# A fused state-space and expert layer on one core: y is normalised by ScalarE inside the scan, and the product of slot tables reads its operand contiguously

**Trace summary.** The page is one execution under the profiler, slowest core; times in us unless marked ns, Lnnn a source line. Parts: engine busy times, 40 slices in busy tenths (PEclk is TensorE's granted clock), DMA queues, the critical chain, the costliest instruction groups (busy, mean ns, idle before and its releaser), DMA issues.

```text
span 861.4 us, 16566 instructions
## 1 busy us (share of the span) xinstructions
PE 776.0 (90%) x5996; PEld 690.6 (80%) x5997; DVE 702.4 (82%) x863; ACT 613.2 (71%) x1085; POOL 526.1 (61%) x341
## 2 busy tenths in 40 slices
PE   1899769899989999989999899998988999999990
PEld 0333338799989899988999899997856999999990
DVE  4786999799999899998999999999774555555554
ACT  1566998989999899998999999964322444443422
POOL 6030006899989999979999799992002444444420
PEclk9999979999999999999999999999986999999995
DMA  3323026676786876867858788776630111111106
GB/s 80 83 104 81 7 47 187 135 186 192 185 262 173 206 220 166 233 197 168 242 147 209 210 211 229 176 191 209 211 111 24 46 43 42 43 46 45 42 19 228
DMA packets 86612, 121.33 MB, mean 141 GB/s; under 512 B 47368, under 2 KB 60216, under 8 KB 86552
## 3 DMA queue, kind: packets, MB, share of 16 engines
q1 hardware_dynamic: 75896, 91.59, 35.8%
q0 software_dynamic: 8352, 27.07, 15.2%
q10 hardware_dynamic: 2304, 1.87, 0.6%
HBM read 98.47 MB, written 22.04 MB: 140 GB/s over the span
## 4 chain that ended last, share of the span: by engine, by line
PE 42%; DVE 20%; ACT 19%; POOL 11%; issue 5%; DMA 2%; DVEq 0%; ACTq 0%; SPq 0%; POOLq 0%
PE ps L1557 11%; DVE arena L922 9%; PE ps L1910 9%; ACT arena L1375 8%; POOL arena L669 8%; PE ps L1893 6%; ACT arena L1342 6%; PE ps L1706 4%; PE ps L1898 4%; PE ps L1590 2%; PE ps L1763 1%; POOL arena L646 1%; PE ps L1593 1%; ACT arena L1383 1%; DVE stats L723 1%
## 5 line engine op out<-in xcount | busy, mean ns | idle before, releaser
L669 POOL TENSOR_TENSOR arena<-arena 128x1024 f32<-128x1024 f32 x192 | 394.5, 2361 | 104.8 <-DVE arena L922 102.3
L922 DVE TENSOR_TENSOR_SCAN arena<-arena,ps 128x1024 f32<-128x1024 f32 x192 | 423.9, 2270 | 18.1 <-PE ps L1706 9.4
L1557 PE MATMUL ps<-ident,arena 128*128 128x128 f32 (+2 forms) x2758 | 354.7, 276 | 47.2 <-DVE arena L761 16.4
L1557 PEld LDWEIGHTS ps<-ident,arena 128*128 128x128 f32 (+2 forms) x2758 | 309.2, 142 | 73.5 <-issue 31.9
L1375 ACT ACTIVATE arena<-arena,neg_a 128x510 f32<-128x510 f32 x384 | 241.3, 711 | 0.1
L677 POOL DMA_INDIRECT arena<-x_rows,arena x39 | 37.8, 970 | 147.3 <-DVE arena L1096 67.5
L1706 PE MATMUL ps<-arena,ln_in 128*128 128x128 f32 x672 | 93.1, 280 | 0.0
L1706 PE MATMUL ps<-arena 128*128 128x128 f32 x672 | 90.7, 275 | 0.0
L1706 PEld LDWEIGHTS ps<-arena,ln_in 128*128 128x128 f32 x672 | 85.1, 197 | 0.0
L1910 PE MATMUL ps<-arena,ln_in 128*128 x468 | 82.7, 327 | 0.8 <-DVE arena L1126 0.8
L1706 PEld LDWEIGHTS ps<-arena 128*128 128x128 f32 x672 | 82.6, 192 | 0.0
(11 more groups left out here) (220 smaller groups left out, 872.2 us busy)
## 6 DMA issues: line engine op xcount, KB each, us to landing
arena<-b_rows SPq DMA_DIRECT2D x64, 512.0 KB, 4.3
arena<-ws SPq DMA_DIRECT2D x16, 576.0 KB, 6.4
arena<-wf POOLq DMA_DIRECT2D x16, 576.0 KB, 8.9
arena<-hf POOLq DMA_DIRECT2D x16, 576.0 KB, 9.0
arena<-diagonals_of_b SPq DMA_DIRECT2D x32, 256.0 KB, 4.1
arena<-diagonals_of_b SPq DMA_DIRECT2D x32, 192.0 KB, 4.4
summed_first<-arena SPq DMA_DIRECT2D x8, 576.0 KB, 4.8
summed_second<-arena SPq DMA_DIRECT2D x8, 576.0 KB, 5.7
```

Of the source, the lines that this page charges most:

```text
L669: g_.tensor_tensor(state[i % STATES], state[i % STATES], c_bc[u % C_BUFS], ALU.mult).then_inc(s_mul, 1)
L922: v.tensor_tensor_scan(o, a, x, 0.0, ALU.mult, ALU.add).then_inc(s_scan, 1)
L1557: return mm(o, src, ident[at:at + parts, at:at + parts], start=start, stop=True, is_transpose=True, skip_group_check=True)
```

**Starting point.**

| what | us |
|---|---|
| median of 3 runs | 862.23 (861.16 to 864.19) |
| profiled execution, its own time | 863.93 |
| its span in the trace | 861.4 |
| PE busy | 776.0 (90%) |
| DVE busy | 702.4 (82%) |
| ACT busy | 613.2 (71%) |
| POOL busy | 526.1 (61%) |

**Computes.**

```python
# layer 1, input x normalised; DI = 384 channels, 16 states, two directions
u = silu(conv(xi)); dt = softplus(...)
h = exp(dt * A) * h + (dt * u) * B_t          # scan over 256 tokens, forward and backward
y = sum_n h_n * C_t + u * D_skip              # both directions merged
y = layernorm(y) * gamma + beta               # over the 384 channels of a token
out = (y * silu(z)) @ W_out + residual
# layer 2: each normalised token goes to its 2 best of 8 experts
logits -> top 2 -> gates; out += gate * (relu(x @ W1 + b1)**2 @ W2 + b2)
```

**Modification.**

- Moments of y of groups 0 to 2 are refined into scales by VectorE in two steps inside the scan (groups 0 and 1 in group 2, group 2 in group 3), and ScalarE normalises these 12 tiles there, one per unit.
- In groups 2 and 3 every second odd unit takes its fourth tile by the diagonal product too, without the extra ScalarE copy `x_s`.
- VectorE multiplies the second half of the last item by C; GpSimd the first.
- The transposes of y of group 0 stand ahead of the last two sums of the scan, in other banks; `w_out` is loaded earlier, to another place.
- `hot_a` is laid out so that the held product streams 78 contiguous columns; the two writes into it become strided.
- Constant products: 3+3 become 2 ahead of the y transposes, 12 of one block become 4 ahead of the held product, 3 become 1 ahead of the slot loop.

```diff
@@ -183,6 +183,7 @@
                  [cut([TG, DI]) for _ in range(2)]]
         dtu_b = dtu_t[1][0].rearrange("p t c -> p (t c)").rearrange("p (a b) -> p a b", b=GT)
         used[0] = max(used[0], DTU_AT)
+        w_out_sb = arena[:, used[0]:used[0] + DB * C].rearrange("p (a b) -> p a b", b=C)
         dtu = cut([DB, GT])
         used[0] += SKEW
         c_bc[0] = cut([PAIR, GT])
@@ -231,7 +232,7 @@
         hot_b = slot_flat[:, 0:HOT_B].bitcast(BF16).rearrange("p (a b i) -> p a b i", b=P, i=PART)
         by_place = slot_flat[:, 0:HOT_B].bitcast(BF16).rearrange("p (a i b) -> p a i b", b=P, i=PART)
-        hot_a = slot_flat[:, HOT_B:HOT_B + HOT_A].bitcast(BF16).rearrange("p (h a b i) -> p h a b i", h=2, b=SLOTS, i=PART)
+        hot_a = slot_flat[:, HOT_B:HOT_B + HOT_A].bitcast(BF16).rearrange("p (a i h b) -> p a i h b", h=2, b=SLOTS, i=PART)
         is_slot = slot_flat[:, HOT_B + HOT_A:HOT_B + HOT_A + HOT_A // 2].bitcast(BF16).rearrange("p (a b i) -> p a b i", b=SLOTS, i=PART)
         w1_at = used[0]
         w1 = cut([E, WC])
@@ -242,7 +243,6 @@
         x_cur = [cut([2 * P]) for _ in range(2)]
         w1_cur = [cut([WC]), ln_flat[:, KT * H:KT * H + WC]]
         routed = cut([TILES, RC])
-        w_out_sb = cut([DB, C])
         rt = {n: cut([TILES, E]) for n in ("a", "b", "logit", "top", "hot0", "hot1", "gate", "f")}
         rt_i = cut([TILES, E], U32)
@@ -301,7 +302,7 @@
         def by_diagonal(u):
-            return TG - u % 2
+            return TG - (u % (2 if u < UG * (NG - 2) else 4) == 1)
         def diagonals(u):
@@ -455,6 +458,10 @@
             g, r = divmod(u, UG)
             return g, r // 2, r % 2
+        def early(g):
+
+            return (0, TG * (NG - 2)) if g == NG - 2 else (TG * (NG - 2), TG)
+
         def alone(eng):
             eng.sem_inc(s_passed, 1)
@@ -666,7 +673,8 @@
                     add_weights(e, hf1, hf2, s_hebb)
                 pool.wait_ge(s_scan, i + 1)
-                g_.tensor_tensor(state[i % STATES], state[i % STATES], c_bc[u % C_BUFS], ALU.mult).then_inc(s_mul, 1)
+                n = PAIR if i < ITEMS - 1 else 1
+                g_.tensor_tensor(state[i % STATES][:, 0:n], state[i % STATES][:, 0:n], c_bc[u % C_BUFS][:, 0:n], ALU.mult).then_inc(s_mul, 1)
             pool.wait_ge(s_sum, ITEMS)
@@ -925,13 +933,28 @@
                 dve.wait_ge(s_yv, g + 1)
                 moments(lambda t: y_all[g][:, t, :], TG * g, TG, mv, s_ln_y)
+            def scales_y(g):
+
+                t0, n = early(g)
+                dve.wait_ge(s_rstd_y, g - NG + 3)
+                newton(t0, n, mv, rs)
+                v.scalar_tensor_tensor(y_neg[:, t0:t0 + n], mv[:, t0:t0 + n, 0], -1.0, rs[:, t0:t0 + n], ALU.mult, ALU.mult).then_inc(s_y_scale, 1)
+
             for g in range(NG):
                 for r in range(UG):
                     for blk in range(DB):
                         scan(IG * g + DB * r + blk)
                         if g and r == 0 and blk == 2:
                             moments_y(g - 1)
-
+                        if g >= NG - 2 and r == 4 and blk == 2:
+                            scales_y(g)
+
+
+
+            dve.wait_ge(s_c_ld[(NU - 1) % C_BUFS], 16 * ((NU - 1) // C_BUFS + 1))
+            dve.wait_ge(s_scan, ITEMS)
+            half = state[(ITEMS - 1) % STATES][:, 1, :]
+            v.tensor_tensor(half, half, c_bc[(NU - 1) % C_BUFS][:, 1, :], ALU.mult).then_inc(s_mul_v, 1)
             alone(dve)
             def norm_y(g):
@@ -964,16 +987,12 @@
                     last = v.tensor_scalar(x_g[g][:, t, :], resid[:, i, :], mv2[:, i, 0:1], rs2[:, i:i + 1], ALU.subtract, ALU.mult)
                 last.then_inc(s_xg, 1)
-            dve.wait_ge(s_rstd_y, 1)
-            newton(0, TG * (NG - 1), mv, rs)
-            norm_y(0)
+            gate_y(0)
             moments_y(NG - 1)
-            norm_y(1)
-            gate_y(0)
-            norm_y(2)
             gate_y(1)
-            dve.wait_ge(s_rstd_y, 2)
+            dve.wait_ge(s_rstd_y, 3)
             newton(TG * (NG - 1), TG, mv, rs)
+            dve.wait_ge(s_yn, NG - 1)
             norm_y(3)
             add_layer(0)
             gate_y(2)
@@ -1080,7 +1099,7 @@
                 return entries(m).unsqueeze(2).to_broadcast([P, 4, SLOTS, PART])
             v.tensor_tensor(is_slot, iota_8[:, 0:SLOTS, :].unsqueeze(1).to_broadcast([P, 4, SLOTS, PART]), each(slot_f), ALU.is_equal).then_inc(s_is_slot, 1)
             dve.wait_ge(s_is_slot, 1)
-            v.tensor_tensor(hot_a[:, 0], is_slot, each(row_hi[:]), ALU.mult).then_inc(s_hot_a, 1)
+            v.tensor_tensor(hot_a[:, :, :, 0, :].rearrange("p a i b -> p a b i"), is_slot, each(row_hi[:]), ALU.mult).then_inc(s_hot_a, 1)
             for part in range(2):
                 v.tensor_tensor(hot_b[:, part], iota_8, entries(place_f)[:, part, :].unsqueeze(1).to_broadcast([P, P, PART]),
                                 ALU.is_equal).then_inc(s_place, 1)
@@ -1344,6 +1363,14 @@
                     last = a.activation(x_s, dtu_t[g % 2][d][:, TG - 1, :], ACT.Copy, scale=bt[:, TG * g + TG - 1, col + 1:col + 2])
                 last.then_inc(s_x_t, 1)
+            def norm_y_early(g, i):
+
+                act.wait_ge(s_y_scale, g - NG + 3)
+                y = y_all[i // TG][:, i % TG, :]
+                last = a.activation(y, y, ACT.Identity, scale=rs[:, i:i + 1], bias=y_neg[:, i:i + 1])
+                if i % TG == TG - 1:
+                    last.then_inc(s_yn, 1)
+
             def keep_y(g):
                 act.wait_ge(s_sum, IG * (g + 1))
@@ -1418,12 +1445,15 @@
                     times_d(g, r - 1)
                 if u % EACH == 3:
                     scale_slow(u // EACH)
-                if u == UG * (NG - 1) + 4:
-                    rstd(0, TG * (NG - 1), mv, rs, s_ln_y, NG - 1, s_rstd_y)
-
-
-            act.wait_ge(s_sum, ITEMS)
-            keep_y(NG - 1)
+                if g >= NG - 2 and r == 3:
+                    rstd(*early(g), mv, rs, s_ln_y, g, s_rstd_y)
+                if g == NG - 2 and 7 <= r < 15:
+                    norm_y_early(g, r - 7)
+                if g == NG - 1 and r in (6, 8, 10, 12):
+                    norm_y_early(g, TG * (NG - 2) + (r - 6) // 2)
+
+
+            act.wait_ge(s_dtu_t, 2 * TG * NG)
             act.dma_start(w_out_sb, w_out).then_inc(s_w_out, 16)
             def keep_y_t(g):
                 act.wait_ge(s_yt_ps, g + 1)
@@ -1431,7 +1461,7 @@
                     act.wait_ge(s_o_ps, g - YT + 1)
                 for blk in range(DB):
-                    a.activation(y_t[g % YT][:, blk, :], ps[:, blk, :], ACT.Identity, scale=gb_out_sb[:, 0, blk:blk + 1],
+                    a.activation(y_t[g % YT][:, blk, :], ps[:, Y_T_BANKS[g > 0][blk], :], ACT.Identity, scale=gb_out_sb[:, 0, blk:blk + 1],
                                  bias=gb_out_sb[:, 1, blk:blk + 1]).then_inc(s_yt, 1)
             def store_x(g):
@@ -1455,6 +1485,7 @@
                 rstd(TG * g, TG, mv2, rs2, s_ln2, g + 1, s_rstd2)
             keep_y_t(0)
+            keep_y(NG - 1)
             rstd(TG * (NG - 1), TG, mv, rs, s_ln_y, NG, s_rstd_y)
             keep_y_t(1)
             keep_y_t(2)
@@ -1496,7 +1527,7 @@
             act.wait_ge(s_is_slot, 1)
             for k in range(TOP):
                 parts = slice(2 * k, 2 * (k + 1))
-                a.activation(hot_a[:, 1, parts], is_slot[:, parts], ACT.Copy, scale=row_lo[:, k:k + 1]).then_inc(s_hot_a, 1)
+                a.activation(hot_a[:, parts, :, 1, :].rearrange("p a i b -> p a b i"), is_slot[:, parts], ACT.Copy, scale=row_lo[:, k:k + 1]).then_inc(s_hot_a, 1)
             def copy_x(s, half):
                 act.wait_ge(s_slot_in, s + 1)
@@ -1711,6 +1742,8 @@
                 g, k = divmod(i, IG)
                 blk = i % DB
                 pe.wait_ge(s_mul, i + 1)
+                if i == ITEMS - 1:
+                    pe.wait_ge(s_mul_v, 1)
                 if g and k == 0:
                     pe.wait_ge(s_yv, g)
@@ -1727,6 +1760,21 @@
                 for blk in range(DB):
                     c = t * DB + blk
                     transpose(y_ps[:, P * c:P * c + P], u_all[g][:, blk, P * t:P * t + P], P, start=False)
+
+            def y_transposes(g):
+
+                pe.wait_ge(s_yn, g + 1)
+                if g == 0:
+
+                    pe.wait_ge(s_scan, ITEMS - 1)
+                    pe.wait_ge(s_dtu_t, 2 * TG * NG)
+                if g > 1:
+
+                    pe.wait_ge(s_yt, DB * g)
+                for t in range(TG):
+                    for blk in range(DB):
+                        last = transpose(ps[:, Y_T_BANKS[g > 0][blk], P * t:P * t + P], y_all[g][:, t, P * blk:P * blk + P], P)
+                last.then_inc(s_yt_ps, 1)
             for i in range(2, TG + 2):
                 first_dtu_transposes(i)
@@ -1742,6 +1790,8 @@
                         first_dtu_transposes(n)
                 if i == LAG:
                     pe.wait_ge(s_dtu_t, 2 * TG)
+                if i == ITEMS + 1:
+                    y_transposes(0)
```

(26 more changed lines are left out.)

**After the run.** New time over old: 1.0096, so slower.

The changed kernel takes 872.59 us (median of 20 runs, 870.86 to 874.55), the kernel before 864.04 us over 20 runs. The ratio is 1.0096 with a 95% interval of 1.0078 to 1.0113: slower by about 8.3 us (the two medians are 8.6 us apart). Two of the 20 runs of the kernel before took 872.6 and 873.2 us, the other 18 between 861.2 and 866.4 us.

The account below looks back on a forecast made before the run. It took nearly full engines to bound the scan, then VectorE's order of work, then single-file slot tables and the loop start. Plus 5.3, minus 3.8, 3.0 and 1.0 gave minus 2.5, 859.7 us; it expected 859.5, range 853.5 to 864.5.

Parts of the forecast that it names:

- The price of the chains: Inside the scan: two chains of five small VectorE operations, each first one held off by GpSimd, about 3.2 us a chain.
- That a little of it would be absorbed: In the scan: with a little of the added work absorbed, the scan was taken to grow by 5.3 us.
- ScalarE as the way to the other side: In the scan: eight normalisations in group 2 delay nearly full ScalarE, costing 10 us, giving 864.5 us; slower overall had chance 0.25.
- The order behind the scan: After the scan: VectorE loses a refining step and twelve normalisations, group 3's normalisation ends near 595.8, not 599.62: minus 3.8 us.
- The held product: Behind the scan: 8 constant products instead of 24 start it sooner, the strided write slows one-hots 0.5 us: minus 3.0 us.
- The start of the loop over the slots: At the slot loop: fewer constants start the first transposes 1 us sooner; with TensorE's clock low a little longer, minus 1.0 us.

**Why the prediction was wrong.**

The forecast was a small gain, 859.5 us; the kernel became slower by about 8.3 us. The main cause is the two chains of five small VectorE operations that were put between scans to refine the scales of y (a Newton step and the shift). With them left out, and ScalarE's normalisations kept, the kernel took 863.8 us, as the kernel before did (ratio 0.9995, 0.9970 to 1.0020), and the scan was 8.7 us shorter. Step by step:

- **The price of the chains: the mechanism was right, the size was not, and this is the term that missed by most.** The prediction took 3.2 us for each chain, since a like operation at the end of the scan of the kernel before had been held off for 2.37 us by GpSimd's multiply, and 5.3 us for the scan as a whole. Measured, the first operations of the chains took 5.76 and 2.93 us, the scan fell behind by 6.45 and 3.63 us at the two chains, and it grew by 11.4 us as a whole. The second chain was near its forecast; the first cost double. GpSimd's product dt*u for the next group, 3.55 us, stands just ahead of it, so GpSimd had three multiplies to do there, and VectorE's operation ended only with the last of them. The other four operations add 0.8 us, and GpSimd and TensorE then stand idle for 3.0 to 3.8 us until the next scan is through.
- **That a little of it would be absorbed.** At the chains it was not: GpSimd and TensorE worked off their queues during the wait and could not work ahead. A later stall of 2.45 us of the kernel before was missing in the profiled execution, but was there in four other traces with the chains. With the chains given to GpSimd the kernel took 867.94 us: 5.4 us of the scan came back, and GpSimd's 2.6 us for the first chain became a step of 2.1 us, the second chain one of 2.0 us.
- **ScalarE as the way to the other side.** The prediction named the right sign with the wrong engine: ScalarE's added work is seen in one step of 1.5 us, where the copy of y of group 2 comes late, and in no loss of 10 us. With the chains left out and ScalarE's work kept, the scan was 2.7 us longer than before; 0.8 us of it are four small steps that stayed without the normalisations too, and whose cause is open.
- **The order behind the scan: right, and a little too low.** The forecast was 3.8 us; from the last scan's end the last normalisation of y ended 4.4 us sooner (12.6 against 17.0 us), and so did the work behind it up to the slot flags (57.5 against 61.9 us).
- **The held product, which finds the rows of the slots: the failed step is the strided write of its one-hot operand, which the new layout brings, taken as 0.5 us.** VectorE's write took 5.44 us against 0.81, and ScalarE's two 5.59 against 1.52. The forecast gain of 3.0 us from the missing constants is real: with the old layout and fewer constants the product ended 6.37 us after the one-hot flags of the slots were ready, against 9.47 before. The strided writes gave back 3.25 us, all of it.
- **The start of the loop over the slots, forecast as a gain of 1.0 us.** The first product did come 1.8 us sooner, but the loop paid it back: it took 180.4 to 182.1 us with the fewer constants and 178.6 with them, the clock granted at 0.71 to 0.92 over its first 8 us against 1.00. Putting the constants back left the time as it was (ratio 1.0106, 1.0087 to 1.0125, against 1.0096).

Forecast and measured, as differences of the profiled executions: scan +5.3 and +11.4; behind the scan -3.8 and -4.4; held product -3.0 and +0.15; loop with its start -1.0 and +1.6. The measured span has 1.5 us more in the part ahead of the scan, which took 131.5 to 133.4 us in the traces. The base was 862.2 us, a median of three; over 20 runs the kernel before took 864.0, which adds to the miss of the time itself.

**What to carry to other kernels.**

Before a small VectorE operation with both inputs in SBUF is moved between other work, look at what GpSimd has queued at that very place: its price is GpSimd's backlog, not its own 0.17 us, and in a loop where both are nearly full little absorbs it. Here the same kind of chain cost 6.45 us behind a backlog of three multiplies and 3.63 us where GpSimd was nearly through; other places for it were not tried. When a layout is turned so that one reader becomes contiguous, price the writers of it too: here the 32 matmuls followed each other some 80 ns closer while they streamed, about 2.5 us at most (an estimate from starts 65 and 146 ns apart), and the two writes ahead of them lost 4.6 and 4.1 us, side by side. Constants that only keep TensorE busy can be removed where real work waits behind them, but the clock of the work behind has to be counted with it.

**What the runs showed of the hardware.**

- A VectorE operation on 128x8 that wants two SBUF inputs was held for 5.76 us: through the rest of the GpSimd multiply that was running and the two behind it. Each of these began some 0.65 us before the one ahead of it had ended (398.76 against 399.42), and VectorE's operation ended 0.03 us after the last. VectorE's scans, with one input in SBUF and one in PSUM, ran beside the same multiplies.
- VectorE and ScalarE, writing 16-bit elements 156 bytes apart at the same time, took 4.4 and 4.5 ns an element (5.44 us for 1248; 5.59 us for 2 x 624). With contiguous writes and reads 16 bytes apart it was 1.9 and 2.2 ns, and with both contiguous 0.65 and 1.2 ns. Whether the two engines slow each other there was not tried.
- TensorE streaming 78 columns of 16-bit elements 16 bytes apart started a matmul every 146 ns at a granted clock of 0.50, and every 143 ns at 1.00 in the kernel before: the clock made no difference to it. With the columns contiguous it was 65 ns at 0.50; no run has that at 1.00. The Trainium skill, "SBUF — State Buffer", section "Door 1: The DMA port swizzle", has SBUF lines of 16 bytes, with a penalty for each access that crosses to a new one; the stream and the reads agree in kind, as both step one such line per element.
- The scan is steady and its stalls are not: in the changed kernel 49 of the 63 steps from unit to unit agree with the kernel before to 0.015 us, while single stalls of 0.9 to 2.5 us appear or not with the same code.
